# Token rows sorted by expert with one-hot matmuls before they are written out, in place of one indirect write per token row

**Profiler page.** How to read it: one execution, slowest core, us unless ns; L and a number is a source line. 1 busy time by engine, 2 the same in 40 slices (tenths; PEclk the granted TensorE clock), 3 DMA queues, 4 the chain that set the end, 5 groups by cost and what they waited for, 6 DMA issues and landing times.

```text
span 1628.9 us, 31021 instructions
## 1 busy us (share of the span) xinstructions
PE 1017.4 (62%) x7248; PEld 687.2 (42%) x7249; DVE 977.8 (60%) x1940; ACT 789.6 (48%) x1493; POOL 1058.6 (65%) x1061
## 2 busy tenths in 40 slices
PE   6685343110267777736955512208999999999975
PEld 1343232010144334415544411205777777777754
DVE  5667756630154444436755525506888888888865
ACT  2231222130265555530222213408999999999960
POOL 5000777777577777775247777874777777777774
PEclk9897556555565555558955555558999999999998
DMA  4000000310122222206000042111111111111108
GB/s 88 4 0 0 23 25 26 72 47 26 37 72 65 64 65 62 61 24 159 0 15 27 26 105 75 33 34 39 56 54 55 56 50 55 57 55 57 57 16 237
DMA packets 125554, 84.73 MB, mean 52 GB/s; under 512 B 50812, under 2 KB 110342, under 8 KB 125504
## 3 DMA queue, kind: packets, MB, share of 16 engines
q1 hardware_dynamic: 98320, 57.71, 13.7%
q0 software_dynamic: 26944, 25.97, 5.2%
q10 hardware_dynamic: 240, 0.44, 0.1%
HBM read 37.32 MB, written 33.33 MB: 43 GB/s over the span
## 4 chain that ended last, share of the span: by engine, by line
PE 39%; POOL 32%; issue 16%; DVE 5%; DMA 4%; SPq 2%; ACT 1%; POOLq 0%; DVEq 0%; ACTq 0%
POOL rows_ffn L516 25%; PE bank L804 18%; PE bank L820 9%; POOL y_ffn L539 7%; PE bank L678 5%; DMA y_ffn<-A,DIS 2%; SPq L444 1%; PE bank L793 1%; DMA B<-y_ffn 1%; PE bank L875 1%; PE bank L597 1%; PE bank L603 1%; PE bank L648 1%; PE bank L640 1%; PE bank L611 1%
## 5 line engine op out<-in xcount | busy, mean ns | idle before, releaser
L516 POOL DMA_INDIRECT rows_ffn<-ROWS,IDX x392 | 407.3, 1039 | 289.0 <-DVE IDX L1414 167.7
L539 POOL DMA_INDIRECT y_ffn<-A,DIS x450 | 446.2, 992 | 151.7 <-issue 114.8
L804 PE MATMUL bank<-XS,WSTK 128*114 128x512 f16 (+2 forms) x1796 | 462.2, 387 | 54.9 <-DVE A L1556 46.1
L1556 DVE SCALAR_TENSOR_TENSOR A<-bank,FB,A 114x512 f32<-114x512 f32 (+2 forms) x449 | 306.2, 682 | 201.5 <-ACT A L1066 104.1
L1066 ACT ACTIVATE A<-bank,FB 114x512 f32<-114x512 f32 (+2 forms) x449 | 284.4, 633 | 41.4 <-issue 15.4
L820 PE MATMUL bank<-FB,A 114*128 114x128 f16 (+2 forms) x3140 | 273.2, 230 | 6.1 <-DVE A L1545 4.9
L1074 ACT ACTIVATE A<-A 114x512 f16<-114x512 f32 (+2 forms) x449 | 256.3, 571 | 36.8 <-DVE A L1556 36.4
L804 PEld LDWEIGHTS bank<-XS,WSTK 128*114 (+2 forms) x1796 | 208.3, 126 | 147.8 <-issue 83.7
L820 PEld LDWEIGHTS bank<-FB,A 114*128 114x128 f16 (+2 forms) x3140 | 217.8, 102 | 76.2 <-issue 17.8
L211 DVE TENSOR_TENSOR A<-A 128x256 f16<-128x256 f32 (+2 forms) x337 | 202.3, 600 | 21.5 <-ACT A L1074 21.1
L793 PE MATMUL bank<-ident,RINS 128*128 128x128 f16 x450 | 63.7, 254 | 183.2 <-DMA RINS<-rows_ffn 150.5
(11 more groups left out here) (221 smaller groups left out, 1164.7 us busy)
## 6 DMA issues: line engine op xcount, KB each, us to landing
FB<-RES SPq DMA_DIRECT2D x56, 198.5 KB
RINS<-rows_ffn SPq DMA_DIRECT2D x113, 65.0 KB
RINS<-rows_ffn SPq DMA_DIRECT2D x56, 130.0 KB
y_ffn<-A,DIS POOLq DMA_INDIRECT x450, 2.2
rows_ffn<-ROWS,IDX POOLq DMA_INDIRECT x392, 2.2
A<-y_ffn SPq DMA_DIRECT2D x10, 512.0 KB, 7.3
B<-y_ffn SPq DMA_DIRECT2D x10, 512.0 KB, 7.2
FB<-RES SPq DMA_DIRECT2D x113, 33.5 KB
```

The costliest lines, as they stand in the source:

```text
L516: pool.indirect_dma_start(scr[t], bass.IndirectOffsetOnAxis(ap=IDX[:, k, n:n + 1], axis=0), ROWS[:, n, :], None).then_inc(sem(f"{t}_dispat ...
L539: pool.indirect_dma_start(ybuf[t], bass.IndirectOffsetOnAxis(ap=DI[t][v][:, q:q + 1], axis=0), YG[t][v][:, q, :], None, bounds_check=TOPK ...
L804: m = pe.matmul(ps[1 + 2 * w + parity(u, k)][0:l.sizes[k], 0:l.S], WSTK[:, bass.ds(e * l.stk + ((w * l.K + k) * 2 + part) * l.R, l.sizes[k])],
L1556: dve.scalar_tensor_tensor(HID[c % RING][0:r, 0:l.S], ps[3 + b][0:r, 0:l.S], RB[t][v][0:r, l.K * C + l.K + k:l.K * C + l.K + k + 1], SIL[b ...
```

**Old kernel.**

| what | us |
|---|---|
| median of three runs | 1628.73 |
| span of the profiled execution | 1628.9 |
| POOL (GpSimd) busy | 1058.6 |
| PE (TensorE) busy | 1017.4 |
| DVE (VectorE) busy | 977.8 |
| ACT (ScalarE) busy | 789.6 |
| 392 indirect writes of token rows, L516, POOL busy | 407.3 |
| 450 indirect writes of results, L539, POOL busy | 446.2 |
| layer 0: first token-row write starts | 164.2 |
| layer 0: first row load of the experts starts | 431.8 |
| layer 0: results' last wait, start of combine's loads | 738.1 |
| layer 1: VectorE's last routing operation (L1423) | 943.0 |
| layer 1: first row load of the experts starts | 1101.5 |

**Computes.**

```python
x = x + conv_part(_ln_c(x))                 # L0: two binary convolutions with batch norms; L1: one
t = _to_tokens(x)                           # 12,544 x 64
h = _ln_t(t)
probs = softmax(h @ router)                 # 16 experts in layer 0, 8 in layer 1
top_p, top_i = top_k(probs, 2); gate = top_p / sum(top_p)
t = t + sum_k gate[k] * w_down[top_i[k]] @ (silu(w_a[top_i[k]] @ h) * (w_b[top_i[k]] @ h))
x = _from_tokens(t, x)
```

**Modification.** Blocks are now 112 columns (224 tokens), 56 of them, in 7 chunks of 8. A block's rows with a slot's route number go through TensorE: a one-hot matrix made by VectorE (`one_hots`, four compares of 512 elements) for each half and choice, 16 matmuls that bring up to 512 sorted rows into PSUM, two ScalarE copies into `SRT`, and one indirect DMA, each of its 128 descriptors four slots of 66 words. In each block each expert's count is rounded up to a multiple of four, which enters the fixed tile counts. The chunks are software-pipelined across the engines.

```diff
-TT = COLS // P
+TP = 112
+TT = COLS // TP
+QUAD = 4
-WORDS = C + 1
+WORDS = C + 2
+PIECES = 2 * WORDS
+OHR = 4
+SRING = 4
-        self.tiles = (TOKENS * TOPK + experts * (slots - 1)) // slots
+        self.tiles = (TOKENS * TOPK + TT * (QUAD - 1) * experts + experts * (slots - QUAD)) // slots
-FIRST, CHUNK, GROUP = 8, 11, 4
+CHUNK, GROUP = 8, 4
...
                 for c in range(len(CHUNKS)):
-                    pool.wait_ge(sem("rows_tagged"), chunk_events(l, c))
-                    pool.wait_ge(sem("slots_found"), TOPK * chunk_events(l, c) - 1)
-                    for piece in range(2):
-                        dispatch(c, piece, 0)
...
+                    pool.wait_ge(sem("quads_found"), chunk_events(l, c))
+                    for b in blocks(c):
+                        pool.wait_ge(sem("rows_sorted"), sorted_halves(l, 2 * b + 2))
+                        pool.indirect_dma_start(quads, bass.IndirectOffsetOnAxis(ap=QIDX[:, b:b + 1], axis=0),
+                                                SRT[:, b % SRING, :], None, bounds_check=l.rows // QUAD - 1, oob_is_err=False)\
+                            .then_inc(sem(f"dispatched{b % SRING}"), 16)
...
+                def sort(c):                                   # TensorE
+                    for b in blocks(c):
+                        pe.wait_ge(sem("one_hot"), 4 * (LAYERS.index(l) * TT + b + 1))
+                        pe.wait_ge(sem("ln_low"), counted(l, c * len(CHUNKS[0]) + (b - blocks(c).start) // GROUP))
+                        for half_ in range(2):
+                            h = 2 * b + half_
+                            bank = sort_bank(h)
+                            after(pe, "rows_sorted", sorted_halves(l, h - 2) if h >= 3 or l is L1 else 0)
+                            for jj in range(2):
+                                for k in range(TOPK):
+                                    for s in range(HALVES):
+                                        at = jj * PIECES + 2 * k
+                                        m = pe.matmul(bank[:, at:at + PIECES - 2], OH[b % OHR][:, s, k, 2 * half_ + jj, :],
+                                                      DATA[c % 2][:, 2 * (b - blocks(c).start) + s, 2 * k:2 * k + PIECES - 2],
+                                                      start=(k == 0 and s == 0), stop=(k == 1 and s == 1),
+                                                      skip_group_check=True)
+                            m.then_inc(sem("sorted"), 1)
...
+                for c in range(len(CHUNKS)):                   # TensorE
+                    count(c)
+                    if c + 1 < len(CHUNKS):
+                        for j in range(len(CHUNKS[0])):
+                            mean(c + 1, j)
+                        for j in range(len(CHUNKS[0])):
+                            turn(c + 1, j)
+                    sort(c)
...
+                for c in range(len(CHUNKS)):                   # ScalarE
+                    exp(c)
+                    if c + 1 < len(CHUNKS):
+                        if l is L0:
+                            relu(c + 1)
+                        squares(c + 1)
+                        std(c + 1)
+                    rows(c)
+                    if c + 1 < len(CHUNKS):
+                        high(c + 1)
...
+            def one_hots(l, c):                                # VectorE
+                for b in blocks(c):
+                    if b >= OHR or l is L1:
+                        dve.wait_ge(sem("sorted"), sorted_halves(l, 2 * (b - OHR + 1)))
+                    for s in range(HALVES):
+                        for k in range(TOPK):
+                            at = 2 * (b - blocks(c).start) + s
+                            dve.tensor_scalar(OH[b % OHR][:, s, k, :, :].rearrange("p j q -> p (j q)"), IOTA4[0:TP, :],
+                                              SLOTV[0:TP, k, at:at + 1], None, ALU.is_equal).then_inc(sem("one_hot"), 1)
...
+                front(0)                                       # VectorE
+                token_norm(l, 0)
+                for c in range(len(CHUNKS)):
+                    choose(l, c)
+                    if c + 1 < len(CHUNKS):
+                        front(c + 1)
+                    place(l, c)
+                    gate_values(l, c)
+                    one_hots(l, c)
+                    if c + 1 < len(CHUNKS):
+                        token_norm(l, c + 1)
...
-                    dve.tensor_scalar(DI[t][v], RIN[t][v][:, :, C:C + 1].rearrange("p q o -> p (q o)"), -1.0,
-                                      float(TRASH), ALU.mult, ALU.add).then_inc(sem("route_taken"), 1)
+                    ends = RIN[t][v].bitcast(F16).rearrange("p q (w u) -> p q w u", u=2)[:, :, 0:WORDS:WORDS - 1, :]
+                    dve.tensor_reduce(DIW[t][v % 2], ends, AX.XY, ALU.add).then_inc(sem("route_summed"), 1)
+                    dve.wait_ge(sem("route_summed"), tile_event(l, i + 1))
+                    dve.tensor_scalar(DI[t][v], DIW[t][v % 2], -1.0, float(TRASH), ALU.mult, ALU.add).then_inc(sem("route_taken"), 1)
```

More of the change, by code:

```diff
@@ L21 @@
 P = 128
-TT = COLS // P
+TP = 112
+TT = COLS // TP
 NTOK = TT * HALVES
+QUAD = 4
+QB = P
 TOKENS = N * PIX
@@ L140, in program @@
         DIS = sb("DIS", [P, SLOTS], U32)
+        RST = {"ffn0": [RSTB[:, u, 0:CHUNK * L0.E] for u in range(2)],
+               "ffn1": [RSTB[:, u, CHUNK * L0.E:CHUNK * (L0.E + L1.E)] for u in range(2)]}
+        DIW = {l.tag: [DIWS[:, u * QMAX:u * QMAX + l.QS] for u in range(2)] for l in LAYERS}
         DI = {l.tag: [DIS[:, v * l.QS:(v + 1) * l.QS] for v in range(l.ring)] for l in LAYERS}
@@ L172, in program @@
         NORMED = [WSTK[:, u * 2 * GROUP * P:(u + 1) * 2 * GROUP * P].bitcast(F32) for u in range(2)]
+        DATA0, OH0 = 4 * GROUP * P, 4 * GROUP * P + 2 * CHT * PIECES
+        DATA = [WSTK[0:TP, DATA0 + u * CHT * PIECES:DATA0 + (u + 1) * CHT * PIECES].rearrange("p (n r) -> p n r", r=PIECES)
+                for u in range(2)]
+        OH = [WSTK[0:TP, OH0 + r * 4 * QUAD * QB:OH0 + (r + 1) * 4 * QUAD * QB]
+              .rearrange("p (s k j q) -> p s k j q", s=HALVES, k=TOPK, j=QUAD) for r in range(OHR)]
         ps = [ctx.enter_context(nc.psum_tensor(f"bank{i}", [P, 512], F32)) for i in range(8)]
@@ L227, in loads, with scattered @@
         def loads(l, i, v):
-            return 32 * (i // l.ring + 1) if isinstance(i, int) else (i - v) * (32 // l.ring) + 32
+            n = 32 * (i // l.ring + 1) if isinstance(i, int) else (i - v) * (32 // l.ring) + 32
+            return n if l is L0 else 32 * len(range(v, L0.tiles, L0.ring)) + n
+        def scattered(l, v, n):
+            return n if l is L0 else 16 * L0.QS * len(range(v, L0.tiles, L0.ring)) + n
         def behind(l, i, v, k, n):
@@ L304, in images, with blocks, sorted_halves, sort_bank @@
         def images(c):
-            reach = [0] + [-(-groups[-1][1] * P // PIX) for groups in CHUNKS]
+            reach = [0] + [-(-groups[-1][1] * TP // PIX) for groups in CHUNKS]
             return range(reach[c], reach[c + 1])
[L309 to L317, removed]
+        def blocks(c):
+            return range(CHUNKS[c][0][0], CHUNKS[c][-1][1])
+        def sorted_halves(l, n):
+            return LAYERS.index(l) * 2 * TT + n
+        def sort_bank(h):
+            return ps[(2, 4, 7)[h % 3]]
+        def block_e(ap, l):
+            return ap.rearrange("p (b e) -> p b e", e=l.E)
+        def e_block(ap, l):
+            return ap.rearrange("p (e b) -> p b e", b=CHUNK)
         def counted(l, index):
@@ L426, in _ @@
                     load_weights(places[v], v)
-                for piece in range(2):
-                    sp.wait_ge(sem(f"{t}_dispatched{piece}"), dispatched(len(CHUNKS) - 1, piece, TOPK - 1))
+                for v in range(SRING):
+                    sp.wait_ge(sem(f"dispatched{v}"), 16 * (TT // SRING) * nth(l))
                 sp.wait_ge(sem(t + "_padded"), 16 * (l.E + 1))
@@ L439, in _ @@
                 for v in range(l.ring):
-                    sp.wait_ge(sem(f"{t}_scattered{v}"), len(range(v, l.tiles, l.ring)) * l.QS * 16)
+                    sp.wait_ge(sem(f"scattered{v}"), scattered(l, v, len(range(v, l.tiles, l.ring)) * l.QS * 16))
                 for n, groups in enumerate(YPIECES):
@@ L511, in _ @@
                             .then_inc(sem("norm_squared"), 1)
[L514 to L517, removed]
+                quads = scr[t].rearrange("(g j) w -> g (j w)", j=QUAD)
                 for c in range(len(CHUNKS)):
[L520 to L531 removed]
+                    pool.wait_ge(sem("quads_found"), chunk_events(l, c))
[4 more added lines that the diff above has]
+                            .then_inc(sem(f"dispatched{b % SRING}"), 16)
                 parts = max(len(l.pool_lows), 1)
@@ new lines, in route, with mean @@
+                E = l.E
+                n = 2 * CHUNK
+                def mean(c, j):
+                    a, b = CHUNKS[c][j]
+                    g = c * len(CHUNKS[0]) + j
+                    if l is L0:
```

(79 more changed lines are left out.)

287 lines of the change are left out of this document (149 added, 138 removed).

**Effect.** The kernel now needs 10.0% more time.

The kernel became slower: 1791.65 us median (four runs, 1789.42 to 1795.45) against 1629.72 us before on the same chip. The ratio is 1.0996, 95% interval 1.098 to 1.1012. The profiled execution has a span of 1787.7 us, 158.8 us more than before.

The account below looks back on a forecast made before the run. VectorE's and TensorE's routing, then weight preparation, was to bound the experts' starts. Later starts (22, 59 us), tiles (28, 26) and combining (3) sum to 138 us, 1767 us, lowered to 1745, range 1680 to 1800.

Parts of the forecast that it names:

- What fewer writes can save: At the end of both layers' routing: the writes outlast the weights' preparation by at most 83 and 48 us, all that can be saved.
- The routing's length: Sorting chunks: 36 us each in layer 0 and 32 in layer 1, seven each; routing ends near 403 and 1050 us.
- a sort at half clock: TensorE in each routing chunk: 128 sorting matmuls at 0.17 us each, priced at clock 0.53, take 22 us.
- The experts' starts: After routing and weight preparation: weights ready at 453 and 1160 us, 22 and 59 us later than the writes landed before.
- The tiles: Experts' stages: padding raises tiles from 113 to 124 and 56 to 59, at 2.6 and 8.7 us each, adding 28 and 26 us.
- Combining: The combine stages: working in 56 blocks adds 3 us.
- The shading: Whole kernel: 1767 us lowered to 1745 because the clock may rise in the sort or its waits overlap better.
- The way to faster: Routing: pipelined chunks of some 20 us, experts start 51 and 31 us earlier, kernel near 1604 us; chance of faster 0.06.

**Why the prediction was right, and where it missed.**

The main cause of the measured outcome: the sorting made VectorE's routing last longer than the writes that it replaced (VectorE's busy time there rose from 105 to 195 us in layer 0 and from 73 to 160 in layer 1), and the weights' preparation stands behind routing, so that the experts start 32.2 us later in layer 0 and 47.7 us later in layer 1. Of these 79.9 us, 37 are a wait of the sort for buffers whose writes have not landed, the held-up first write of a chunk above all: with eight buffers in place of four and nothing else changed the kernel took 1753.3 us in place of 1791.7. The rest is read from the busy times and not isolated by a run. The second cause is padding to groups of four, which adds 11 and 3 tiles: with 10 and 3 of them taken away the kernel took 1743.9 us, 25.3 us less in layer 0's tiles and 24.4 in layer 1's. The third is a second small VectorE operation for the route words of each tile: put alone into the kernel before, it made layer 1's tiles 17.8 us longer. Combining took 12.0 us more. In the two traces the starts (79.9), the tiles (25.2 and 41.6) and combining (12.0) add up to the 158.8 us between the spans, within 0.1.

- **What fewer writes can save.** The prediction read that the weights were ready 83 and 48 us before the writes had landed, and that no more than this could be won. The direction is borne out: GpSimd lost 261 us of token-row writes and none of it reached the end, because in both layers the weights are now ready after the last write (453.3 against 411.75 us for its issue in layer 0). The size was read too large. Behind the weights' preparation stand 10.2 us in layer 0 and 5.35 in layer 1 until the first row load (the queue and its loads of weights), which the writes had hidden, so that the most to be won was about 73 and 43 us. This bound is read from the two traces; no run of the kernel before with fewer writes has a time.
- **The routing's length.** Forecast were 36 and 32 us a chunk; measured 37.0 and 32.5 (from the first chunk's placing to the sixth's). Layer 0's routing was to end near 403 us and ended at 402.4. The compares were priced at 0.29 us and took 0.27. That a chunk's VectorE work is not all of its length was right: with hardly any compares a chunk of layer 0 lost 3.4 us where VectorE lost 7.4 us of work. But 36 and 32 are not the sum of the prediction's own prices (9 us of compares, 22 of sorting, 20 to 22 of other VectorE work), so that their closeness is in part luck.
- **A part of the loop that was not seen.** GpSimd's first write of a chunk is held up while VectorE runs its compares (2.8 to 4.9 us in place of 0.97), and with four buffers the sort waits for that write. With eight buffers, everything else unchanged, the kernel took 1753.3 us: 38 us of the 162 are the waits for these buffers. The forecast had a chunk's length nearly right for a partly wrong reason: it blamed a sort at half clock of 22 us, while the sort's matmuls were busy for 10.6 us a chunk (148.0 us over 14 chunks) and waited for buffers and compares in between.
- **The experts' starts.** They were to come 22 and 59 us later, together 81, and came 32.2 and 47.7 us later, together 79.9. This closeness is luck, as two misses cancel. Layer 0's start was put at the moment the weights are ready, 453 us, and the first row load came 10.2 us behind that. In layer 1 the same step took 5.35 us, but routing was 11 us shorter than forecast (from 815.2 to 943.2 us before, from 878.6 to 1102.8 after: 96 us more, not 107), and the weights took 104.6 us behind it in place of 110.
- **The tiles.** Layer 0 was forecast at 28 us and gave 25.2. Layer 1 was forecast at 26 us and gave 41.6: this is the term that was mis-sized most. The forecast took the tile at 8.7 us of before and counted only three more of them, which is right as far as it goes (24.4 us measured for the three), while the change also made VectorE take the route words in two dependent operations, 0.16 and 0.17 us, in the stage in which TensorE is busy 468 of 487 us. Put alone into the kernel before, they made it 1650.0 us in place of 1631.8, and four tiles 34.96 us in place of 33.53.
- **Combining.** Forecast 3 us, measured 6.0 in the middle and 6.0 at the end; read from the traces, not tested.
- **The shading.** The terms summed to 138 us, 1767 us. The forecast moved this down to 1745 for a clock that might rise and waits that might overlap. The clock was indeed higher in the sort, 0.64 against the 0.53 of the row that priced the matmuls, but moving down was wrong: what the sum lacked (10.2 us at layer 0's start, 15.6 in layer 1's tiles, 9.0 in combining) was more than what it had too much (11.3 us at layer 1's start, 2.8 in layer 0's tiles). The measured time lies inside the range, near its upper end, 47 us above the likeliest time.
- **The way to faster** (20 us a chunk) is excluded by VectorE's own work of 27.7 us a chunk in layer 0 and 22.9 in layer 1. Its experts' starts, 51 and 31 us earlier, do not follow from 20 us a chunk either: seven chunks of 16 and 12 us less would have the weights ready at 341 and 1076 us, 90 and 25 us ahead of the writes of before.

**What to carry to other kernels.**

Before an engine is relieved, ask which track stands right behind it and how far, counted to the first load that both tracks hold up: here some 73 and 43 us was all that 261 us of saved GpSimd time could bring, and the relief was paid for on the engine that led that second track. A small operation added to a loop can cost more than its own length: here one of 0.16 us a tile and the wait for it cost 0.32 us a tile, 18 us in all. And where GpSimd issues writes beside long runs of VectorE compares, give the buffers enough depth that nothing waits for the write that is held up.

**What the runs showed of the hardware.**

- The first indirect write that GpSimd issues in a chunk, during a run of VectorE's 112x512 f16 compares, takes 2.84 to 4.95 us in 13 of the 14 chunks of the kernel after, and 5.8 us in 13 of 14 with half of the sort's matmuls, where nearly all other writes take 0.97. In the chunks whose compares were taken away it takes 0.97. In 11 of the 13 chunks of the kernel after it ends 0.84 to 0.88 us after a run of compares has ended or paused. The writes right behind it take 0.97 us also where compares still run beside them. What decides that one write is held and the next is not stays open.
- The size of a row hardly changes what an indirect write of 128 descriptors costs GpSimd: a median of 0.96 us with 65 words each before, 0.97 with 264 words each after. That is why fewer and larger writes relieved it so much.
- With the sort's matmuls halved (704 to 450 in four chunks of layer 0, all of TensorE's counted), TensorE's busy time hardly fell, 86.6 to 81.4 us, with the granted clock at 0.64 and at 0.50. The Trainium skill, page "TensorE: Matmul & The Clock Gate", section "🔬 Part 1: The HAM clock gate (the "warmup" mystery)", describes a clock that is granted by TensorE's recent activity; the trace agrees in the direction, since the stretch with less work had the lower level.
